# One image's softmax sums on VectorE, and three changes of order in a fused vision-text transformer block

**Profiler page.** The page is one execution under the profiler, slowest core; times in us unless marked ns, Lnnn a source line. Parts: engine busy times, 40 slices in busy tenths (PEclk is TensorE's granted clock), DMA queues, the critical chain, the costliest instruction groups (busy, mean ns, idle before and its releaser), DMA issues.

```text
span 984.2 us, 22116 instructions
## 1 busy us (share of the span) xinstructions
PE 813.4 (83%) x7394; PEld 605.1 (61%) x7394; DVE 706.3 (72%) x2068; ACT 416.9 (42%) x1568; POOL 453.8 (46%) x451
## 2 busy tenths in 40 slices
PE   4779889889988988998898899889986449999930
PEld 2545676677666767766676776667676237666620
DVE  4768778786877777787787768777674527777746
ACT  4451842662184257227525722752474013434310
POOL 0327543664374356447435644653561304444420
PEclk9979999999999999999999999999999669999975
DMA  9514000110010001001000100100040334444489
GB/s 363 190 49 169 3 1 20 34 32 20 9 47 12 20 26 40 20 1 50 16 20 22 44 20 1 42 23 2 21 117 15 99 121 143 145 143 144 144 296 361
DMA packets 40125, 74.84 MB, mean 76 GB/s; under 512 B 8528, under 2 KB 28368, under 8 KB 39504
## 3 DMA queue, kind: packets, MB, share of 16 engines
q1 hardware_dynamic: 23672, 44.95, 13.7%
q0 software_dynamic: 9600, 17.93, 5.8%
q10 hardware_dynamic: 6744, 10.55, 3.1%
HBM read 44.48 MB, written 28.89 MB: 75 GB/s over the span
## 4 chain that ended last, share of the span: by engine, by line
PE 60%; DVE 15%; ACT 10%; issue 5%; DMA 4%; POOL 3%; SPq 2%; ACTq 0%; DVEq 0%; POOLq 0%
PE ps L1523 14%; ACT vp_space L826 8%; PE ps L1598 7%; PE ps L1756 6%; PE ps L1561 5%; PE ps L1650 5%; PE ps L1534 4%; PE ps L1769 4%; PE ps L1621 3%; PE ps L1571 3%; POOL vp_space L689 2%; DVE probT_space L1092 2%; DMA rope_space<-expert_results 2%; PE ps L1749 2%; PE ps L1586 2%
## 5 line engine op out<-in xcount | busy, mean ns | idle before, releaser
L826 ACT ACTIVATE vp_space<-ps,smax 114x114 f32<-114x114 f32 x512 | 173.1, 388 | 68.5 <-DVE smax L1079 68.1
L689 POOL TENSOR_TENSOR vp_space<-vp_space,srec 114x456 f32<-114x456 f32 x128 | 123.6, 994 | 106.0 <-DVE srec L1086 105.6
L1523 PE MATMUL ps<-xT,w_parts 128*128 128x456 f16 x768 | 159.0, 361 | 12.2 <-DVE xT L1055 12.2
L679 POOL TENSOR_TENSOR qk_space<-qk_space,rope_space 128x456 f32<-128x456 f32 x64 | 73.6, 1151 | 177.8 <-DVE rope_space L1067 177.7
L1523 PEld LDWEIGHTS ps<-xT,w_parts 128*128 128x128 f16 x768 | 74.3, 99 | 83.0 <-issue 17.7
L826 ACT ACTIVATION_READ_ACCUMULATOR vp_space<-ps,smax 114x1 f32 x512 | 122.8, 240 | 0.0
L750 POOL DMA_INDIRECT expert_results<-qk_space,e_id x72 | 69.1, 959 | 100.4 <-DVE qk_space L1449 85.9
L1571 PE MATMUL ps<-first,vp_space 114*114 114x114 f32 x512 | 73.6, 274 | 28.9 <-DVE h L1125 16.3
L1598 PE MATMUL ps<-w_parts,oT 128*114 128x256 f16 x768 | 89.9, 274 | 2.6 <-DVE oT L1118 2.6
L1079 DVE TENSOR_REDUCE smax<-ps 114x4 f32<-114x456 f32 x128 | 74.0, 625 | 24.4 <-PE ps L1561 24.3
L697 POOL DMA_INDIRECT expert_lists<-rows,row_of x64 | 73.0, 1140 | 38.1 <-issue 21.6
(11 more groups left out here) (195 smaller groups left out, 1455.9 us busy)
## 6 DMA issues: line engine op xcount, KB each, us to landing
vp_space<-expert_lists SPq DMA_DIRECT2D x72, 144.5 KB, 2.2
w_space<-in_w_all SPq DMA_DIRECT2D x8, 512.0 KB, 13.5
w_space<-in_w SPq DMA_DIRECT2D x1, 4096.0 KB, 12.0
qk_space<-expert_results SPq DMA_DIRECT2D x8, 456.0 KB, 7.0
rope_space<-expert_results SPq DMA_DIRECT2D x8, 456.0 KB, 10.0
qk_space<-in_patches SPq DMA_DIRECT2D x9, 384.0 KB, 13.5
h<-in_txt SPq DMA_DIRECT2D x8, 308.0 KB
sums_without_experts<-h ACTq DMA_DIRECT2D x8, 308.0 KB
```

Source lines behind the costliest of these rows:

```text
L689: s_norm.by(nc.gpsimd.tensor_tensor(p, p, srec[0:N, b % 2, r, :].unsqueeze(2).to_broadcast([N, 4, N]), ALU.mult))
L826: last = nc.scalar.activation(prob[0:N, b % 2, r, j, :], ps[0:N, bank, j * N:(j + 1) * N], ACT.Exp, bias=smax[0:N, b % 2, r, j:j + 1], acc ...
L1523: last = nc.tensor.matmul(ps[:, bank, 0:GT], wqk[:, wp, kc, which, half, j * 128:(j + 1) * 128], xT[:, xp, kc, :], start=(kc == 0 and (wp, ...
```

**Starting point.**

- time, median of 3 runs: 986.11 us (982.32 to 987.7)
- profiled execution: time, span: 986.1 us, 984.2 us
- TensorE busy: 813.4 us (83%)
- VectorE busy: 706.3 us (72%)
- ScalarE busy: 416.9 us (42%)
- GpSimd busy: 453.8 us (46%)
- exponentials (line 826), accumulator reads: 173.1 us, 122.8 us
- chain that ended last: PE 60%, DVE 15%, ACT 10%, issue 5%, DMA 4%, POOL 3%

**Task.**

```python
h = tok(x)                                   # layernorm, projection, layernorm, class token, positions
h = concatenate([h, txt], axis=1)            # 32 x 114 x 256
h = h + attn(layernorm(h))                   # layernorm, q k v, rope, softmax, out projection
h = h + ffn(layernorm(h))
# attn, for each image and head
dots = einsum('bhqd,bhkd->bhqk', rope(q), rope(k)) * 64 ** -0.5
out = einsum('bhqk,bhkd->bhqd', softmax(dots), v) @ w_out
# ffn: gate (2 of 4 groups, then 2 of 16 experts), the experts' MLPs, the shared MLP
y = einsum('te,ted->td', combine, silu(x @ We1 + be1) * (x @ We3 + be3) @ We2 + be2)
return y + silu(x @ ws1 + bs1) * (x @ ws3 + bs3) @ ws2 + bs2
```

**Change tried.** The exponentials of a group's first image no longer accumulate their row sums; VectorE sums them from the stored exponentials ahead of each reciprocal. On GpSimd the two sets of four scatters move: the first from behind image 0 to behind image 1 and the power that follows it, the second from behind image 1 to behind image 2. On VectorE the low halves of the next tokens come ahead of the second image's statistics and the first variance, and the addition and statistics of the third image come ahead of the norm of the first two. The third output projection goes to bank 2 in place of bank 4.

```diff
--- before.py
+++ after.py
@@ -150,7 +150,7 @@
             put(g, ("o", b, c), 6 + c)
 
     def projected(g, b):
-        put(g, ("wo", b), 4)
+        put(g, ("wo", b), 2 if b == GB - 2 else 4)
 
     def qk(g, *tiles_of_heads, first=0):
         if g < GROUPS - 1:
@@ -433,6 +433,7 @@
         rope_sum = signal("rope_sum", 2 * 2 * QUADS, 2 * 2 * QUADS)
         ahead += [x_high, x_low, rope_mul, rope_sum]
         s_max = signal("s_max", 4 * GB)
+        s_sum = signal("s_sum", 4)
         s_rec = signal("s_rec", 4 * GB)
         s_norm = signal("s_norm", 4 * GB)
         acc_half = signal("acc_half", 2)
@@ -706,14 +707,14 @@
                 normalise(g, 0)
                 if prepare:
                     power(g, 0, 0, 1, ln["a"]["ve"], ln["a"]["rstd"])
-                if g:
-                    scatter_rows(g - 1, 0)
                 normalise(g, 1)
                 if prepare:
                     power(g, 0, 4, 5, a_v3, a_r2)
                 if g:
+                    scatter_rows(g - 1, 0)
+                normalise(g, 2)
+                if g:
                     scatter_rows(g - 1, 1)
-                normalise(g, 2)
                 normalise(g, 3)
                 if g:
                     rows_scattered(g - 1)
@@ -824,7 +825,8 @@
                         bank = TURN[g, ("s", b, r)][0]
                         for j in range(QUADS):
                             last = nc.scalar.activation(prob[0:N, b % 2, r, j, :], ps[0:N, bank, j * N:(j + 1) * N], ACT.Exp,
-                                                        bias=smax[0:N, b % 2, r, j:j + 1], accum_out=ssum[0:N, b % 2, r, j:j + 1])
+                                                        bias=smax[0:N, b % 2, r, j:j + 1],
+                                                        accum_out=ssum[0:N, b % 2, r, j:j + 1] if b else None)
                         taken[bank].by(last)
 
                 def take_oT(b, c):
@@ -1083,6 +1085,9 @@
 
                     for r in banks:
                         await_taken(dve, g, ("s", b, r))
+                        if b == 0:
+                            s_sum.by(nc.vector.tensor_reduce(ssum[0:N, b % 2, r, :], prob[0:N, b % 2, r, :, :], AX.X, ALU.add))
+                            own(s_sum, r + 1)
                         s_rec.by(nc.vector.reciprocal(srec[0:N, b % 2, r, :], ssum[0:N, b % 2, r, :]))
 
                 def take_probs(b, banks=range(4)):
@@ -1277,17 +1282,17 @@
                 row_max(3)
                 add_attention(1)
                 take_probs(2)
+                if prepare:
+                    split_tokens(g)
                 token_stats(1)
                 images_variance(0)
-                if prepare:
-                    split_tokens(g)
                 row_reciprocal(3)
                 split_heads(2)
                 turn_next(0)
+                add_attention(2)
+                token_stats(2)
                 dve.wait_ge(lists_done.sem, lists_done.at(g, 0))
                 token_norm(0)
-                add_attention(2)
-                token_stats(2)
                 split_heads(3)
                 turn_next(1)
                 split_rows(0)
```

**Estimate beforehand.** TensorE was taken to head the chain of waits (60%) in each of eight passes; net about 1.9 us times seven plus about 1 us in the last made 14 us, taken as 13: 973 us, range 966 to 982 us.

**Effect.**

| | before | after |
|---|---|---|
| median of 4 runs | 986.9 us (982.32 to 989.57) | 959.71 us (958.88 to 962.04) |
| span of the profiled execution | 984.2 us | 957.0 us |
| accumulator reads of ScalarE | 512, 122.8 us | 384, 93.3 us |

A forecast was written before the change was run, and what follows sets the result against it.

The forecast's parts named there:

- The waits that were counted: TensorE's two waits late in the pass, for the low halves and the bank: 0.8 + 1.5 = 2.3 us per pass.
- The bank's wait: Last image's transposes: TensorE's 1.53 us wait for the third output projection's bank goes, with bank 2 and the earlier addition.
- The low halves: Late in the pass: VectorE could make them 0.82 us earlier; 0.8 us gained in seven passes preparing a next group.
- The sums: Early in the pass: VectorE's four sums and waits, about 2.8 us; idle stretches absorb 2.3 us, 0.3 to 0.5 us delays.
- The scatters: New places leave GpSimd room; normalisations start sooner, but TensorE isn't waiting for them, so no gain counted.
- set below its own terms: Terms gave 14 us; 13 were taken, as a little may be given back behind VectorE's gate.

**Why the prediction was wrong.**

**The direction and the places were right, the size was half of what came.** The forecast was 13 us of gain (973 us); it became about 26 us (959.7 us). The waits that were counted gave about what was forecast for them; what had no term was time lost to TensorE's clock.

**The main cause.** Putting the third output projection in another bank (2 in place of 4), with the addition that empties it ahead of the token norm, gives 17 of the 26 us: with these two edits alone the kernel took 967.6 us against 984.8 us. TensorE had waited 1.5 to 1.7 us per pass in the last image's transposes for that bank, and behind that wait its granted clock had fallen to half in two of the passes. The earlier low halves give the rest: with them added it took 960.2 us, as long as the whole change.

**The bank's wait, put at 1.5 us per pass, was 1.8 us.** From the first transpose to the attention it took 4.02 us before and 2.22 us with the bank and addition alone, in the mean of seven passes; in the last pass, without a next group, the changed kernel saved only 0.8 us. That is 13.4 us (seven times 1.8, and 0.8) against the 12 us of eight times 1.5.

**The low halves, put at 0.8 us, gave 0.8 us.** From the third image's attention to the next q projection it took 2.93 us before and 2.11 us after, in the mean; 5.7 us in seven passes.

**The sums, put at a loss of 0.3 to 0.5 us per pass, cost 0.4 us.** Four of them took 0.60 to 0.61 us each, and the last three run beside GpSimd's multiplications. The Trainium skill, page "SBUF — State Buffer", section "Who interferes with whom", says that a `tensor_reduce` on this chip never contends with GpSimd for their shared SBUF ports; the trace agrees, as the first sum, ahead of the multiplications, took 0.61 us as well. In the last pass the sums gave back 1.4 us, so that they cost 1.6 us over all (seven times 0.43 less 1.4). In the total they neither gave nor took: with them as the only edit the kernel took 985.1 us against 984.8 us, and the whole change without them took 959.75 us against 959.7 us. Without them half clock cost 0.9 us in each of three passes, and with them 0.9 us in one, which about makes up for the 1.6 us.

**The scatters were rightly put at nothing.** Two kernels that differ by the scatters' places alone, both with the other bank, the earlier addition and the earlier low halves and with the sums left on ScalarE, took 960.2 us with the old places and 959.75 us with the new ones.

**The step that failed: the waits of one pass were multiplied by the number of passes, and that pass was one that lost little to the clock.** The durations came from the third pass, which took 85.2 us; its neighbours took 89.6 and 88.1 us, and the sum had no term for that. In the trace before, nine stretches of 3.4 us ran at half the granted clock, at 1.2 GHz. By the delay of what follows, against the same work at full clock, four of them cost 3.7 us together (10 us into a pass: the third image's scores began 16.1 to 16.8 us behind the v projection, and 15.45 us in a kernel without these stretches) and two 2.9 us (in the attention right behind the bank's wait). The second to the seventh pass took 522.5 us, against 515.5 us for six of the 85.92 us that a pass took with its waits filled by idle matmuls and no half clock in it; the last pass lost 1.0 us. So all nine cost 8 us, and 1.4 us of it is left for the three at the start of a pass. That is time that no wait shows: the instructions are only longer, 3.23 us in place of 1.79 us for the last image's attention. After the change three stretches of 3.4 us are left where they cost nothing, and one of 6.8 us in the first pass that cost 0.9 us. The sum then is 13.4 us for the bank, 5.7 us for the low halves and 8 us of clock, less 1.6 us for the sums and 0.9 us for that one stretch: 24.6 us. The eight passes took 682.7 us in the trace before and 657.6 us in the one after, 25.1 us less, so about 0.5 us stays unassigned. Of the 12 us between forecast and outcome the clock is thus 7 us; the rest is 1.4 us more from the bank, 1.6 us less lost to the sums, and the 1.4 us by which the forecast was set below its own terms. The rest of the 27.2 us between the two spans lies ahead of the first pass and behind the last, where nothing was changed.

**That the clock has a price of its own was tested.** With idle matmuls in TensorE's waits, cut to the waits' length, and the order of the kernel before, the stretches at these two places went (10 us into a pass, and in the last image's attention), and the time fell by 6.4 us to 978.4 us, against 3.7 + 2.9 = 6.6 us reckoned. The Trainium skill, page "TensorE: Matmul & The Clock Gate", section "What's actually happening", says that a gate sets the array's clock by how busy TensorE has been recently; the traces agree in so far as the half clock at these two places came behind waits (1.69 us ahead of the attention at 3.23 us) and stayed away from the attention where that wait was filled or taken out. They do not show that such a wait is enough: in two other passes a wait of 1.7 us at the same place had no half clock behind it.

**What stays open.** Why the half clock came in every second pass and not in each. A pass with it is longer, so that the next starts otherwise; that this makes the alternation was not tested. The three stretches at the start of a pass came right behind a wait of only 0.35 us, and their 1.4 us are reckoned from the trace only. The bank and the earlier addition were only tried together; which of the two would do alone is not known.

**What to carry to other kernels.**

Lay the period of each repeat beside the others before pricing a change from one of them: where they alternate, look at the granted clock of the longer ones. A wait of TensorE can cost more than its length, since the work behind it may run at half clock; so a wait taken out can give back more than the row says. A buffer whose release stands in an engine's list behind work that nobody waits for is the first place to look: another buffer and an earlier place for the release, here made together and worth 1.8 us per pass, show in that one wait.

**What the hardware showed that was not expected.**

Useless matmuls made the kernel faster: 5 and 8 of them per pass, 0.2 us each, took 984.9 to 978.4 us, while 12 and 14 made it slower, 997.1 us. And a stretch of half clock can be free: in the changed kernel one of 3.4 us began 14 us into three passes, ahead of a wait for the exponentials, and the passes with it took 83.5 to 83.7 us, those without 83.6 to 83.7 us.
